# A sandwich transformer on 8 cores: linear-attention outputs in two pairs of PSUM banks, rstd of two tiles at a time, and the next group's first steps moved into this group's gating

## The diff under test

Four things are done to the order of the work; the arithmetic on the data stays the same.

- `ps_lo` becomes two tiles of two banks each, and the output products alternate between them. The residual add of tile p - 1 (`l1_update`) comes on VectorE after the statistics of tile p. The transposes for n1 get their own banks, `ps_n1`.
- GpSimd works out rstd of the new `X` for two tiles at a time (`n1_rstd`), not for four, and `n3_rstd` of the next group follows directly.
- The next group's statistics, apply, transposes and product with the basis are moved up into this group's n1 transposes and gate products. On ScalarE the exponential of the gating now follows the four evictions `p_evict` of the next group.
- The projection units are dealt out anew: per group 2, 24 and 6 units (before 4, 24 and 4) ahead of the pf step, from there to the last output product, and in the n1 and gating part. In the first group `n3_evict(2)` and `n3_evict(3)` move ahead of the last residual rows of the sub-layer before, and `x2_make(14)` and `x2_make(15)` behind the state updates.

```diff
--- before.py
+++ after.py
@@ -236,9 +236,11 @@
     with ExitStack() as z:
         with ExitStack() as y:
             ps_t = [ps(y, "ps_t%d" % k, [128, 1024], BF16) for k in range(2)]
+            ps_n1 = [ps(y, "ps_n1%d" % k, [128, 1024], BF16) for k in range(2)]
         with ExitStack() as y:
             ps_dh = [ps(y, "ps_dh%d" % k, [128, 512], F32) for k in range(2)]
-            ps_lo = ps(y, "ps_lo", [128, 1024], F32)
+        with ExitStack() as y:
+            ps_lo = [ps(y, "ps_lo%d" % k, [128, 1024], F32) for k in (1, 0)][::-1]
             ps_pj = [ps(y, "ps_pj%d" % k, [128, 384], F32) for k in range(2)]
             with ExitStack() as x:
                 ps_sa = ps(x, "ps_sa", [128, 512], F32)
...
@@ -632,8 +640,7 @@
         def n3_transposes(p):
             t.wait_ge(s_ap3, p + 1)
             if p % 4 < 2:
-                if p >= 4:
-                    t.wait_ge(s_e5, p - 1)
+                t.wait_ge(s_x3, p // 4 * 4)
             else:
                 t.wait_ge(s_e3, p - 1)
             for c in range(ND):
@@ -656,11 +663,11 @@
         def n1_transposes(p):
             t.wait_ge(s_ap5, p + 1)
             if p % 4 < 2:
-                t.wait_ge(s_hu, min(p // 4 * 4 + 4, 15))
+                t.wait_ge(s_x3, p // 4 * 4 + 3)
             else:
                 t.wait_ge(s_e5, p - 1)
             for c in range(ND):
-                ins = t.transpose(ps_t[p % 2][:, c * 128:(c + 1) * 128], tmd[p % 2][:, c * 128:(c + 1) * 128], idbf[:])
+                ins = t.transpose(ps_n1[p % 2][:, c * 128:(c + 1) * 128], tmd[p % 2][:, c * 128:(c + 1) * 128], idbf[:])
             ins.then_inc(s_t5, 1)
 
         def gate_matmuls(n, tok, mi, dst):
@@ -682,21 +689,20 @@
             gate_matmuls(p, lambda cc: n1b[p // 4 % 2][:, cc * 512 + (p % 4) * 128:cc * 512 + (p % 4 + 1) * 128],
                          0, ps_ng)
 
-        for s4 in range(5):
+        n3_transposes(0)
+        n3_transposes(1)
+        p_matmuls(0)
+        n3_transposes(2)
+        p_matmuls(1)
+        n3_transposes(3)
+        p_matmuls(2)
+        p_matmuls(3)
+        for s4 in range(4):
             k = 32 * (s4 - 1)
             p0 = 4 * s4
-            if s4 == 4:
-                for x in range(32):
-                    proj_unit(k + x)
-                break
-            n3_transposes(p0)
-            n3_transposes(p0 + 1)
-            for u in range(4):
-                p_matmuls(p0 + u)
-                if s4 > 0:
-                    proj_unit(k + u)
-                if u < 2:
-                    n3_transposes(p0 + u + 2)
+            if s4 > 0:
+                proj_unit(k)
+                proj_unit(k + 1)
             for u in range(4):
                 p = p0 + u
                 t.wait_ge(s_pe, p + 1)
@@ -710,7 +716,7 @@
                     ins = t.transpose(ps_pf[:, x * 128:(x + 1) * 128], p_tm[u][:, x * 128:(x + 1) * 128], idbf[:])
                 ins.then_inc(s_pft, 1)
                 if s4 > 0:
-                    proj_unit(k + 4 + u)
+                    proj_unit(k + 2 + u)
             for u in range(4):
                 p = p0 + u
                 if p == 15:
...
+                    proj_unit(k + 14 + u)
             for u in range(4):
                 p = p0 + u
                 t.wait_ge(s_re, p + 1)
-                if p > 0:
-                    t.wait_ge(s_x3, p)
+                if u == 0:
+                    t.wait_ge(s_e5, p0)
+                elif u == 1:
+                    t.wait_ge(s_hu, min(p0 + 4, 15))
+                else:
+                    t.wait_ge(s_x3, p - 1)
                 for half in range(2):
                     for c in range(2):
-                        ins = t.matmul(ps_lo[:, half * 512:(half + 1) * 512], rfm[u][:, c * 128:(c + 1) * 128],
+                        ins = t.matmul(ps_lo[u % 2][:, half * 512:(half + 1) * 512], rfm[u][:, c * 128:(c + 1) * 128],
                                        Zb[:, c * 1024 + half * 512:c * 1024 + (half + 1) * 512],
                                        start=(c == 0), stop=(c == 1))
                 ins.then_inc(s_lo, 1)
                 if s4 > 0:
-                    proj_unit(k + 20 + 2 * u)
-                    proj_unit(k + 21 + 2 * u)
+                    proj_unit(k + 18 + 2 * u)
+                    proj_unit(k + 19 + 2 * u)
+
+
             n1_transposes(p0)
             n1_transposes(p0 + 1)
-            for u in range(4):
-                if s4 > 0:
-                    proj_unit(k + 28 + u)
-                if u >= 1:
-                    n1_gate(p0 + u - 1)
-                if u < 2:
-                    n1_transposes(p0 + u + 2)
+            if s4 > 0:
+                proj_unit(k + 26)
+            n1_gate(p0)
+            n1_transposes(p0 + 2)
+            n1_gate(p0 + 1)
+            if s4 > 0:
+                proj_unit(k + 27)
+            n1_transposes(p0 + 3)
+            if s4 < 3:
+                n3_transposes(p0 + 4)
+                n3_transposes(p0 + 5)
+            if s4 > 0:
+                proj_unit(k + 28)
+            n1_gate(p0 + 2)
+            if s4 < 3:
+                p_matmuls(p0 + 4)
+                n3_transposes(p0 + 6)
             n1_gate(p0 + 3)
+            if s4 > 0:
+                proj_unit(k + 29)
+            if s4 < 3:
+                p_matmuls(p0 + 5)
+                n3_transposes(p0 + 7)
+                p_matmuls(p0 + 6)
+            if s4 > 0:
+                proj_unit(k + 30)
+            if s4 < 3:
+                p_matmuls(p0 + 7)
+            if s4 > 0:
+                proj_unit(k + 31)
+        for x in range(32):
+            proj_unit(96 + x)
         qk_transposes(15)
 
 
...
@@ -1121,11 +1157,11 @@
         n3_evict(0)
         n3_evict(1)
         x2_make(12)
+        n3_evict(2)
         x2_make(13)
+        n3_evict(3)
         y_stats(14)
         y_stats(15)
-        x2_make(14)
-        x2_make(15)
 
         def proj_add(k):
             p, e = k // 8, k % 8
@@ -1188,25 +1224,21 @@
             v.wait_ge(s_rw, n + 1)
 
         ch.link(v.memset(Hf[:], 0.0))
-        for s4 in range(5):
+        def l1_update(p):
+            i, u = 15 - p, p % 4
+            v.wait_ge(s_r4, p + 1)
+            v.scalar_tensor_tensor(xrow(i), ps_lo[u % 2][:], rO[:, p:p + 1], xrow(i), ALU.mult,
+                                   ALU.add).then_inc(s_x3, 1)
+            v.wait_ge(s_x3, p + 1)
+            half_stats(xrow(i), u)
+            v.bn_aggr(mvX[:, 2 * p:2 * p + 2], bst[:, 12 * u:12 * u + 12]).then_inc(s_m5, 1)
+
+        for s4 in range(4):
             k = 32 * (s4 - 1)
             p0 = 4 * s4
-            if s4 == 4:
-                for x in range(32):
-                    proj_add(k + x)
-                break
-            if s4 == 1:
-                v.wait_ge(s_x2y, 16)
             if s4 > 0:
-                for u in range(4):
-                    n3_stats(p0 + u)
-                n3_evict(p0)
-                n3_evict(p0 + 1)
-            for u in range(4):
-                if s4 > 0:
-                    proj_add(k + u)
-                if u < 2:
-                    n3_evict(p0 + u + 2)
+                proj_add(k)
+                proj_add(k + 1)
             for u in range(4):
                 p = p0 + u
                 v.wait_ge(s_pft, p + 1)
...
@@ -1225,7 +1257,11 @@
                                        ALU.add).then_inc(s_hu, 1)
             if s4 > 0:
                 for u in range(4):
-                    proj_add(k + 8 + u)
+                    proj_add(k + 6 + u)
+            else:
+                x2_make(14)
+                x2_make(15)
+                v.wait_ge(s_x2y, 16)
             for u in range(4):
                 p = p0 + u
                 v.wait_ge(s_st, p + 1)
...
-                    proj_add(k + 16 + u)
+                    proj_add(k + 14 + u)
             for u in range(4):
                 p = p0 + u
-                i = 15 - p
                 v.wait_ge(s_lo, p + 1)
-                half_stats(ps_lo, u)
+                half_stats(ps_lo[u % 2], u)
                 v.bn_aggr(mvO[:, 2 * p:2 * p + 2], bst[:, 12 * u:12 * u + 12]).then_inc(s_m4, 1)
+                if u > 0:
+                    l1_update(p - 1)
                 if s4 > 0:
-                    proj_add(k + 20 + 2 * u)
-                    proj_add(k + 21 + 2 * u)
-                v.wait_ge(s_r4, p + 1)
-                v.scalar_tensor_tensor(xrow(i), ps_lo[:], rO[:, p:p + 1], xrow(i), ALU.mult,
-                                       ALU.add).then_inc(s_x3, 1)
-                v.wait_ge(s_x3, p + 1)
-                half_stats(xrow(i), u)
-                v.bn_aggr(mvX[:, 2 * p:2 * p + 2], bst[:, 12 * u:12 * u + 12]).then_inc(s_m5, 1)
-            for u in range(4):
-                if s4 > 0:
-                    proj_add(k + 28 + u)
-                if u >= 1:
-                    gate_evict(p0 + u - 1, ps_ng, p0 + u - 1)
+                    proj_add(k + 18 + 2 * u)
+                    proj_add(k + 19 + 2 * u)
+            l1_update(p0 + 3)
```

(161 more changed lines are left out.)

## What the kernel has to compute

```
# third: x is (8, 2048, 1024) here, one batch element for each core
q_w, k_w, v_w, o_w = basis @ {q,k,v,o}_coeffs.T            # 1024 x 256 each
scores = (x q_w)(x k_w)^T * decay ** max(s - t - 1, 0) * (s > t)
out    = (scores (x v_w)) o_w^T * out_scale
x      = x + layernorm(out)
# fourth, its first steps
n1 = layernorm(layernorm(x))
rw = gating(n1, smha_sim, smha_gates, 2)                     # softmax over 8 experts, in the tile's row
q  = einsum('btc,ech,bte->bth', n1, q_proj, rw)              # k and v alike, h = 128
...
```

## The kernel as it stood

| | before |
|---|---|
| time, median of the runs | 2586.94 us (lowest 2585.63) |
| the profiled execution's own time | 2589.51 us |
| its span on the slowest core, core 5 | 2587.0 us (the cores: 2569.9 to 2587.0) |
| mean granted TensorE clock of that core | 0.914 |
| PE busy / DVE / ACT / POOL | 84% / 44% / 28% / 12% |
| PE busy in 980 to 1060 us (first group, no projections) | 33.34 - 9.79 = 23.55 us in 80 us, most of it at clock 0.50 |
| PE busy in 1060 to 1360 us (the other groups) | 202.92 us in 300 us |

### One profiled run, no edit

How to read it: one execution, slowest core, us unless ns; L and a number is a source line. 1 busy time by engine, 2 the same in 40 slices (tenths; PEclk the granted TensorE clock), 3 DMA queues, 4 the chain that set the end, 5 groups by cost and what they waited for, 6 DMA issues and landing times.

```text
span 2587.0 us, 34071 instructions; the slowest of 8 cores (2569.9 to 2587.0 us)
## 1 busy us (share of the span) xinstructions
PE 2160.3 (84%) x11840; PEld 1079.2 (42%) x11840; DVE 1148.2 (44%) x1888; ACT 736.2 (28%) x1093; POOL 304.5 (12%) x636
## 2 busy tenths in 40 slices
PE   3998895999999953658578566699999999999996
PEld 2444453444444422434345233344444444444442
DVE  5443865566666683455454445311221221221245
ACT  3454763333233212221311344411111111111122
POOL 3100532000000333111110000100000000000023
PEclk8998997999999985778789678799999999999998
DMA  6655765222222734000000500123121121311024
GB/s 160 101 108 128 250 219 158 70 67 82 66 77 71 95 105 69 1 33 17 17 34 1 98 1 1 20 47 65 26 40 33 33 46 21 65 33 33 33 82 147
DMA packets 98597, 177.92 MB, mean 69 GB/s; under 512 B 31728, under 2 KB 46080, under 8 KB 98432
## 3 DMA queue, kind: packets, MB, share of 16 engines
q0 software_dynamic: 64512, 66.68, 15.4%
q1 hardware_dynamic: 33920, 109.06, 13.2%
HBM read 199.88 MB, written 25.17 MB: 87 GB/s over the span
## 4 chain that ended last, share of the span: by engine, by line
PE 74%; DVE 10%; ACT 4%; issue 4%; DMA 3%; POOL 3%; DVEq 0%; POOLq 0%; ACTq 0%; SPq 0%
PE ps_m L921 15%; PE ps_i5a L903 9%; PE ps_h L563 8%; PE ps_i5b L903 8%; PE ps_y L585 8%; PE ps_qkv L406 7%; PE ps_pj L610 7%; DVE bst L942 4%; PE ps_om L827 3%; PE ps_o L484 2%; PE ps_s L466 1%; ACT q_fm L1553 1%; PE ps_w L519 1%; ACT n1b L1488 1%; DMA bq_pp<-L_attn_b_qkv 1%
## 5 line engine op out<-in xcount | busy, mean ns | idle before, releaser
L1319 DVE SCALAR_TENSOR_TENSOR X<-ps_m,rw_tm,X 128x512 f32<-128x512 f32 x256 | 190.9, 750 | 663.9 <-PE ps_m L921 663.9
L921 PE MATMUL ps_m<-w2b,hm 128*128 128x512 bf16 x2048 | 447.6, 379 | 2.1 <-DVE X L1319 2.1
L921 PEld LDWEIGHTS ps_m<-w2b,hm 128*128 128x128 bf16 x2048 | 200.0, 98 | 244.6 <-issue 3.5
L585 PE MATMUL ps_y<-w2c,hf 128*128 128x512 bf16 x1024 | 231.1, 383 | 21.8 <-DVE X L1109 21.8
L903 PE MATMUL ps_i5a<-q_fm,w1b 128*128 128x512 bf16 x1024 | 238.1, 387 | 7.6 <-ACT hm L1571 7.6
L563 PE MATMUL ps_h<-q_fm,w1c 128*128 128x512 bf16 x1024 | 233.7, 381 | 0.0
L903 PE MATMUL ps_i5b<-q_fm,w1b 128*128 128x512 bf16 x1024 | 231.5, 379 | 0.0
L1571 ACT ACTIVATE hm<-ps_i5a 128x1024 bf16<-128x1024 f32 x64 | 65.6, 1024 | 541.1 <-PE ps_i5a L903 541.0
L1109 DVE TENSOR_TENSOR X<-X,ps_y 128x512 f32<-128x512 f32 x224 | 152.5, 686 | 126.7 <-PE ps_y L585 126.4
L610 PE MATMUL ps_pj<-wqkv,n1b 128*128 128x384 bf16 x1024 | 197.3, 347 | 4.8 <-DVE acc L1140 4.8
L406 PE MATMUL ps_qkv<-n_fm,wbuf 128*128 128x512 bf16 x768 | 178.4, 389 | 9.6 <-DVE n_fm L959 9.6
(11 more groups left out here) (303 smaller groups left out, 2301.6 us busy)
## 6 DMA issues: line engine op xcount, KB each, us to landing
wabs<-L_ffn_W SPq DMA_DIRECT2D x64, 512.0 KB, 6.5
tw<-L_ffn_W SPq DMA_DIRECT2D x64, 512.0 KB, 3.7
w1b<-L_ffn_w POOLq DMA_DIRECT2D x8, 2048.0 KB, 14.0
w2b<-L_ffn_w POOLq DMA_DIRECT2D x8, 2048.0 KB, 13.9
xs<-L_attn_x SPq DMA_DIRECT2D x8, 1024.0 KB, 9.6
xin<-L_attn_x POOLq DMA_DIRECT2D x16, 512.0 KB, 9.0
x_sc<-xin POOLq DMA_DIRECT2D x16, 512.0 KB, 6.5
xr<-x_sc SPq DMA_DIRECT2D x16, 512.0 KB, 3.9
```

Of the source, the lines that this page charges most:

```text
L585: ins = t.matmul(ps_y[k % 3][:], hf[n % 2][:, ic * 512 + u * 128:ic * 512 + (u + 1) * 128], w2c[c % 2][:, ic * 1024 + half * 512:ic * 1024 ...
L921: ins = t.matmul(ps_m5[k % 4][:], hm[n % 2][:, ic * 512 + u * 128:ic * 512 + (u + 1) * 128], w2b[:, o + ic * 1024 + half * 512:o + ic * 10 ...
L1319: v.scalar_tensor_tensor(dd, ps_m5[k % 4][:], rw2_tm[:, i * 8 + e:i * 8 + e + 1], dd, ALU.mult, ALU.add).then_inc(s_mev, 1)
```

## Measured

Faster: a run takes 2.3% less time than it did.

| | before | after |
|---|---|---|
| lowest and highest time | 2585.63 to 2586.94 us | 2526.55 and 2527.66 us |
| ratio after / before | | 0.9771, 95% interval 0.9743 to 0.9799 |
| span of the profiled core | 2587.0 us (core 5) | 2524.2 us (core 1) |
| its mean granted TensorE clock | 0.914 | 0.931 |
| first n3 transposes to the last transposes of q and k, median of the 8 cores | 462.9 us | 403.9 us |

The change makes the kernel faster by 2.3% (2.0 to 2.6%), about 59 us.

A forecast was written before the change was run, and what follows sets the result against it. It took chains through in-order programs, with PE waiting and no engine full, as the bound. Savings of 16 us at two transitions, 18 at the first, 7 and 5 summed to 62, taken as 55: 2532 us, range 2514 to 2556.

The forecast's parts named there:

- The likeliest class: Whole kernel: faster by over 2%, chance 0.56, against 0.41 for within 2% and 0.03 for slower by over 2%.
- first transition: First group's first output product to the next group's pf step: 18 us saved, having no projections to hide behind.
- second and third transition: First output product to the next group's pf step in these groups: about 64 us for 80.2, so 16 us saved each.
- last group, from its first output product to the end: Last group of the stretch: 7 us saved, less than elsewhere because no next group follows it.
- start of the first group, net: n3t evictions taken ahead at the first group's start remove most of a 7.11 us wait, about 5 us net.
- The step from 62 to 55 us: Whole sum of savings: cut from 62 to 55 us because chains of this length seldom give all.
- The output products: Each group on PE: two pairs of banks let the fourth start about 14 us after the first, not 21.4.
- only the last update counts: ScalarE in each group: its second apply still waits for the second half of the rstd; evictions gain 8 us, not 15.
- the last eviction of a group: ScalarE's four n1 evictions in each group: they end about 8 us earlier, through the two bank pairs and halved rstd.
- The moved steps: Next group's statistics, apply, transposes and basis products fall into ScalarE's eviction time; they had held the 16.40 us wait.
- the charge for the detours: In-order engine programs: extra transposes and evictions delay each group's last gate products by about 6 us.
- the exponential behind four p evictions: ScalarE's gating exponential, which came 5.72 us after its last eviction, now stands behind these; a cost without its own size.

## Looking back

### Why the prediction was right, and what was mis-sized

The stage is the stretch from the first n3 transposes to the last transposes of q and k. A transition is the stretch from a group's first output product to the next group's pf step, its first transposes of the basis products.

**The total held.** The prediction said 2532 us, range 2514 to 2556, from a sum of 62 us of which 55 were taken. The gain is 59 us, all of it in the stage (462.9 to 403.9 us on the median core). The likeliest class, faster by over 2%, came out. Term by term, from the medians of the eight cores, in us:

| term | expected | measured |
|---|---|---|
| first transition | 18 | 25.4 |
| second and third transition | 16 and 16 | 13.2 and 12.2 |
| last group, from its first output product to the end | 7 | 6.9 |
| start of the first group, net | 5 | 5.0 |
| pf step to first output product, groups two to four | no term | -3.3 |
| sum | 62 | 59.4 |

That the sum comes out so near is in part luck: 7.4 us too few at the first transition stand against 6.6 too many at the next two and 3.3 that had no term. The step from 62 to 55 us had no row behind it; it only moved the miss from 3 us above the measured 59 to 4 us below.

**The main cause, with its number.** Most of the gain is not the overlap with the next group but the earlier evictions of n1 on ScalarE. With one pair of banks for the output products and one rstd for four tiles, everything else changed, the stage was 41.1 us longer (kernel 0.9914 of before, against 0.9771). Alone, the one rstd for four tiles cost 27.4 us and the single pair of banks 13.1. The other way round it is the same: with the moved steps put back behind the gating, banks, rstd and the new start still made the stage 46.6 us shorter than before (416.3 us), of which the start is about 5. The four evictions of a group take 2.9 us each and ScalarE runs them in order behind two applies; with the halved rstd the first of them started 21.3 us after the first output product, so the last ended 41.7 us after it and not 49.8, as before.

**The output products.** The fourth was to start about 14 us after the first, not 21.4: it was 13.2. That only the last update counts behind it, because ScalarE waits for the second half of the rstd, held as well: the trace has a wait of 5.59 us there, and with a single pair the next steps came 2 to 3 us later, not 8. In the first group, without projections, it was 7.4 us.

**The evictions held.** The prediction let the last eviction of a group end 8 us earlier, 32 us in all. On the profiled cores it ended 10.1, 8.1, 7.9 and 8.8 us earlier, 35 in all. Undone in the changed kernel, banks and rstd gave back a little more: 13.3 us at the first transition, 10.1 and 8.8 at the next two and 11.0 in the last group.

**The moved steps, over-sized.** For them 25 us of the sum remain (57 for the three transitions and the last group, less 32); the stage gave 12.4 back when they were put behind the gating again (the kernel 18 us, give or take 10). The term that was too small is the charge for the detours, that the moved transposes and evictions delay the last gate products by about 6 us. In the second group the last gate product had come 0.8 us after the last n1b eviction ended, and now came 10.0 us after it: 9 us of delay. The next pf step was expected about 64 us after the first output product and came after 67.8. These rows of PE of the changed kernel show the detour; the last n1b eviction ended at 1116.59:

```profile
1117.96 0.76 PE L647 MATMUL ps_t<-idbf,tmc 128*128 128x128 bf16 x8 [2.96 <-ACT tmc L1520]
1118.51 2.77 PE L618 MATMUL ps_pj<-wqkv,n1b 128*128 128x384 bf16 x8
1121.07 0.91 PE L675 MATMUL ps_sbf<-n1b 128*128 128x128 bf16 x8
...
1122.02 1.03 PE L659 MATMUL ps_sa<-basis_b,n3t 128*128 128x256 bf16 x8
1124.97 0.93 PE L647 MATMUL ps_t<-idbf,tmc 128*128 128x128 bf16 x8 [1.91 <-ACT tmc L1520]
```

The third tile's gate products (1121.07) stand behind the second moved transposes, which wait for a moved apply that ScalarE runs only after its last n1b eviction, and behind a projection unit; the last ones (1126.54) stand behind a basis product and the third moved transposes. The gating then waited for the fourth n3t eviction as well. In the rows of DVE the last norm was ready, the fourth copy came 5 us later, and the gating behind it:

```profile
1127.53 0.28 DVE L1198 TENSOR_REDUCE glst<-dscr 128x1 f32<-128x128 f32 x1
...
1132.65 0.69 DVE L1124 COPY n3t<-ps_t 128x1024 bf16<-128x1024 bf16 x1 [2.77 <-PE ps_t L647]
1133.26 0.18 DVE L1205 TENSOR_TENSOR lgall<-lgall,den 128x32 f32<-128x32 f32 x1
```

GpSimd had the reciprocal norms at 1129.39, so 3.9 us of that are the copy's place in the order. With the gate products, the gating and its exponential put ahead of most moved steps, the kernel took 2516 us, 11 less, its stage 14.3 us less, and the last gate product came 42.6 us after the first output product and not 51.6: the detour as a whole is shown as a cause, not argued. How it divides between gate products, gating and exponential is not shown. The prediction also named the exponential behind four p evictions as a cost. In the changed kernel it ran at 1135.96, 0.7 us after VectorE had its input ready (1135.25), so in this group its place cost at most 0.7 us; with the gating as late as it was, the p evictions were nearly done by then.

**Part of the detour runs on a slow TensorE.** PE was busy for 16.9 of the 30 us from 1100 to 1130 us, after waits up to 6.05 us, and its mean granted clock there was 0.66 on the changed kernel's profiled core; from 1130 to 1200 us it was 0.98. A projection unit laid there as filling takes almost twice as long:

```profile
1097.01 1.46 PE L618 MATMUL ps_pj<-wqkv,n1b 128*128 128x384 bf16 x8
...
1110.02 2.72 PE L618 MATMUL ps_pj<-wqkv,n1b 128*128 128x384 bf16 x8
...
1118.51 2.77 PE L618 MATMUL ps_pj<-wqkv,n1b 128*128 128x384 bf16 x8
```

The prediction has no term for this. One such unit stands between the last n1b eviction and the last gate product, 1.3 us more than at full clock; what the clock cost in all was not tested by itself. The Trainium skill, page "TensorE: Matmul & The Clock Gate", section "What's actually happening", says that a gate sets the array's clock by how busy it has been recently, at 1.2 or 2.4 GHz. The rows agree: a unit took 2.72 us after a wait of 6.05 us and 1.46 us ahead of it.

**The first transition, under-sized.** 18 us were expected, and it took 25.4 less (79.3 to 53.9); putting the moved steps back cost 13.8 us there, against 3.2 and 3.0 at the others. The gate products were held back there too: on the profiled core the last one came 8.0 us after the last n1b eviction had ended. But the pf step did not wait for them. With the gate products put first, the last one came 6.8 us earlier and the next pf step where it had been (53.6 us after the first output product on the median core, 53.9 in the changed kernel). What TensorE did in the changed kernel between the last gate product and that pf step:

```profile
1035.20 0.34 PE L677 MATMUL ps_sbf<-sim_b,n1b 128*128 128x8 bf16 x8
...
1040.51 1.03 PE L659 MATMUL ps_sa<-basis_b,n3t 128*128 128x256 bf16 x8 [0.68 <-ACT p_tm L1527]
1041.38 2.76 PE L618 MATMUL ps_pj<-wqkv,n1b 128*128 128x384 bf16 x16
1043.98 0.28 PE L716 MATMUL ps_sbb<-idbf,p_tm 128*128 128x128 bf16 x2
```

The two projection units ahead of the pf step are the first of all, find both their buffers free and ran at 1041.38, before the gating ended at 1044.8. At the later transitions the units wait for adds that VectorE runs behind the gating, as in the second group:

```profile
1138.72 2.76 PE L618 MATMUL ps_pj<-wqkv,n1b 128*128 128x384 bf16 x16 [1.90 <-DVE acc L1178]
```

So at the first transition the late gating did not hold up the pf step, a difference that the prediction did not make.

**The start and the end.** 5 us were expected of the earlier n3t evictions: the stretch ahead of the first pf step became 8.4 us shorter and the one behind it 3.4 longer, and undoing it gave 4 to 7 back. The last group was expected to give 7 and gave 6.9.

**What was not undone alone.** The n1 transposes' own banks and the new dealing of the projection units were part of every kernel or went with the moved steps. The three parts that were undone give 41.1, 12.4 and 7.3 us back, 60.8 in sum against a gain of 59.0, so little is left for the rest.

### What to carry to other kernels

A wait that is filled is worth only what it shortens between two fixed points of the chain: here a wait of 16.40 us was filled and the next step came 3 us earlier, because part of the filling stood in front of the chain that had made the wait; with that chain first, it came another 7 to 8 us earlier. Put the last link of the chain first in each engine's order, then the filling. And where an engine works through several tiles in order, give it the first tile's scalars early: one rstd computed in two halves ended the four evictions 6 us earlier in each group and was worth 27 us of the stage, the larger reordering 12.

### What the runs showed of the hardware

A unit of eight 128x384 products took 1.46 us at full granted clock and up to 2.77 us within a stretch of granted clock 0.66 in which PE was idle for 13 of 30 us, so here the filling was dearest where the gaps were. Splitting GpSimd's rstd in two cost little: a power on two columns took 0.71 us and one on four 1.02, and the whole chain 4.0 us for two columns and 4.6 for four. The 36 more instructions came to 7 us of busy time, and the half that ScalarE waits for is the shorter chain.
